# GpSimd waits for each group of four row scatters to land before it sends the next four

## Chip, cores and metric

One core of one Trainium2 chip. The time is the device time of one execution in microseconds (us); smaller is better. The kernel before took 1201.13 us, the median of three runs (1200.44, 1201.13, 1205.45).

## What is computed

Two transformer-like layers over 4096 tokens of width 256 (16 sequences of 256 steps). Cut to the parts that matter here:

```python
# layer 0: a recurrent scan, then a mixture of 8 experts (top 2), added to x
x = x + L0_ffn(L0_scan(cond_1024, x, ...), ...)
# layer 1, "cond": a shared gated network for every token,
# plus a mixture of 8 small experts, of which each token takes two
s      = sigmoid(x @ router_w.T + t_emb @ router_t_w.T)
idx    = top_k(s + router_bias, 2)
gates  = s[idx] / sum(s[idx])
shared = (silu(x @ sw1.T) * (x @ sw3.T)) @ sw2.T
routed = sum over the two choices of  gate * (gelu(x @ rw1[e].T) @ rw2[e].T)
c = (shared + routed) / 3
# layer 1, "ffn": a quantised network of width 1024 on c
x = x + ffn_quantised(c)
```

## The kernel before

The program has one core and five engines with an instruction queue each: TensorE (PE), VectorE (DVE), ScalarE (ACT), GpSimd (POOL) and SyncE (SP), which issues most DMAs. All waits are written out by hand as semaphore waits; each engine's order of work is fixed in its own function.

Three stages follow each other: the scan of layer 0 with its routing (0 to about 385 us), the experts of layer 0 (to about 765 us), and layer 1. Layer 1 begins with the "mixture" stage (770 to about 1090 us), which is the one that the change touches, and ends with the quantised network.

In the mixture stage the 4096 tokens are 32 tiles of 128, in 8 groups of 4 (`GROUPS`, `GT`). Two strands of work are interleaved on every engine:

- The shared network, cut into `UNITS * GROUPS` units. `shared(v)` in `mixture_pe` does the matmuls of one unit (24 of 128x256 or 512 columns in two units, 12 in an output unit; line 776 is the common matmul), `shared(v)` in `mixture_act` and `mixture_dve` the rest.
- The mixture of experts. Routing is done in three steps over groups 0-1, 2-3 and 4-7 (`STEP_GROUPS`). PE computes scores with matmuls of 8 columns (`router`, also line 776) and ranks (`mix_ranks`, L807, L811); DVE turns them into the slot of every token's two choices (`mix_route_op`); the last operation of a step writes `mslot_of` (L1130).

When the slots of a step are there, GpSimd sends the rows of its groups to their slots in HBM (`mixture_pool`, L1506 to L1517). For every group it loops over the two choices `k` and the four tiles `q` and issues one indirect DMA for each: 128 rows of 260 float32 words, scattered to `mrows` by `mslot_of[:, k, at]`. That makes 64 scatters, 8 a group. Each adds 16 to `moved[g // 2]`, so one semaphore collects 16 scatters of two groups. GpSimd does not wait for any of them.

SP waits for them (L1966 to L2004): it first writes padding rows behind each expert's last slot (`pad_rows_out`, L1971), waits for `moved[0]` to `moved[2]` (L2001), and then loads tile after tile of sorted rows (`load_rows_of`: L1990, L1992, L1995); only before tile 16 does it wait for `moved[3]` (L1979). There are 39 such tiles (`SLOT_TILES`), of 256 or 128 rows of one expert each. PE starts on them after unit 39 (`TILES_FROM` = 40) and does two or so units between two tiles: `tile_transposes` (L879), `tile_first`, `tile_second` (both L776). ACT applies the gelu (L1035), DVE multiplies by the gate and writes the output to one of three buffers (`tile_out`, L1250). GpSimd scatters these outputs to `mresults` (L1523), one or two scatters a tile, 71 in all, in its own order behind the 64 row scatters. `tile_out(n)` waits until the scatters of tile n - 3 have landed (`mstored`, L1249), because it reuses their buffer. Besides the row scatters, SP brings 2 MB of expert weights at the beginning of the stage (`rweights_d`, L1964).

Earlier in the program, GpSimd scatters rows of layer 0 (L1746) and expert results (L1776, accumulating).

Of the kernel before, what the change touches and what calls it, by code (L numbers as in the profile page):

```python
# [28 lines left out]
GT = 4  # L29
# [48 lines left out]

TAIL = 4
MROW = D + TAIL  # L80
STEP_GROUPS = (range(0, 2), range(2, 4), range(4, 8))
STEPS_M = len(STEP_GROUPS)
HALF_STEP = 2 * GT
STEP_TILES = max(len(g) for g in STEP_GROUPS) * GT
STEP_SLOTS = STEP_TILES // HALF_STEP * (HALF_STEP + 1)
# [60 lines left out]
def build_program(nc, zT, xn, h0T, WT, b_row, alphaT, gate_wT, gate_b, w1T, b1T, w2T, b2, rwT, rtwT, rbias,  # L146
                  sw1T, sw3T, sw2T, rw1T, rw2T, fw1n, fb1T, fw2n, fb2, const, pads_d, rows_d, results_d, mrows_d, mresults_d, rweights_d, out):
    ctx = ExitStack()
    with ctx:
# [3 lines left out]
        def sem(name):  # L153
            return ctx.enter_context(nc.semaphore(name))
# [13 lines left out]
        def carve(a):  # L168

            at = [0]  # L170

            def part(n, dt=F32):
                size = n if dt == F32 else n // 2
                piece = a[:, at[0]:at[0] + size]
                at[0] += size
                assert at[0] <= a.shape[-1], at
                return piece if dt == F32 else piece.bitcast(dt)
            return part
# [12 lines left out]
        hid1 = part(2 * HSC * GN, F16).rearrange("p (s c n) -> p s c n", s=2, c=HSC)  # L191
        xsn_flat = part(GROUPS // 2 * GT * MROW)
        yqn = xsn_flat.bitcast(BF16)
# [24 lines left out]
        xrow = [a.rearrange("p (b q n) -> p b q n", b=GROUPS // 2, q=GT)  # L218
                for a in (xsn_flat, work[:, 3072:3072 + GROUPS // 2 * GT * MROW])]
        part = carve(work[:])  # L220
# [35 lines left out]
        stage_flat = stage[:].rearrange("p b n -> p (b n)")  # L256
        mrow = xsn_flat[:, 0:ROW_BUFS * SQ * MROW].rearrange("p (b q n) -> p b q n", b=ROW_BUFS, q=SQ)
        part = carve(obuf_flat)
# [158 lines left out]
        moved = [sem(f"moved{i}") for i in range(GROUPS // 2)]  # L417
# [250 lines left out]
        def blocks_of(n):  # L668
            return 1 if is_half(n) else SQ
# [52 lines left out]
        def tiles_of(m):  # L722
            return len(STEP_GROUPS[m]) * GT

        def first_tile(m):
            return STEP_GROUPS[m][0] * GT

# [7 lines left out]
        def step_of(g):  # L735
            return next(m for m in range(STEPS_M) if g in STEP_GROUPS[m])

# [34 lines left out]
        def mixture_pe(pe):  # L772
# [20 lines left out]
            def router(g):  # L793
                pe.wait_ge(xs_T, 2 * g + 2)
                m = step_of(g)
                if m and g == STEP_GROUPS[m][0]:
                    pe.wait_ge(router_step, MIX_OPS * (m - 1) + 1)
# [708 lines left out]
        def mixture_pool(pool):  # L1506
            rows_flat = mrows_d.rearrange("r s n -> (r s) n")
            for g in range(GROUPS):
                pool.wait_ge(router_step, MIX_OPS * (step_of(g) + 1))
                pool.wait_ge(xn_lo, 2 * g + 2)  # L1510
                pool.wait_ge(tok_set, 1 + g // 4)
                for k in range(2):
                    for q in range(GT):
                        at = GT * g + q
                        pool.indirect_dma_start(out=rows_flat, in_=xrow[g // 4][:, g % 4, q], in_offset=None,
                                                out_offset=bass.IndirectOffsetOnAxis(ap=mslot_of[:, k, at:at + 1], axis=0))\
                            .then_inc(moved[g // 2], 16)  # L1517
            for n in range(SLOT_TILES):
                b = n % TILE_BUFS
                pool.wait_ge(mout_set, n + 1)  # L1520
                pool.wait_ge(mdest_set, n + 1)
                for q in range(blocks_of(n)):
                    pool.indirect_dma_start(out=mresults_d, in_=mout[:, b, q], in_offset=None,  # L1523
                                            out_offset=bass.IndirectOffsetOnAxis(ap=mdest[:, n % GATE_BUFS, q], axis=0))\
                        .then_inc(mstored[b], 16)
# [497 lines left out]
        def _(pool):  # L2023
# [26 lines left out]
            pool.memset(taken[:, E:], 0.0).then_inc(cst_ready, 1)  # L2050
            experts_pool(pool)
            mixture_pool(pool)
            ffn_pool(pool)

# [284 lines left out]
```

## Time and profile before

| | us |
|---|---|
| median of three runs | 1201.13 |
| lowest, highest | 1200.44, 1205.45 |
| the profiled execution's own time | 1205.19 |
| its span, first to last instruction | 1203.4 |
| PE busy | 993.2 (83%) |
| DVE busy | 794.1 (66%) |
| ACT busy | 529.9 (44%) |
| POOL busy | 371.9 (31%) |
| mean granted clock of PE | 0.799 |

Times inside the profile count from the start of the span. "Idle before" is the time for which an engine did nothing ahead of an instruction, with the instruction or transfer that released it; "issue" means that no wait shown by the profile explains it. Spans of POOL instructions are the time in which it writes the descriptors of a DMA, not the transfer itself. A row with x6 merges six instructions that follow each other.

### The profile page before, as it was taken

How to read it: one execution, taken by the hardware profiler on the slowest of the kernel's cores; microseconds unless marked ns; L12 is line 12 of the kernel's file. 1: busy time of each engine (PE TensorE's matmuls, PEld its weight loads, DVE VectorE, ACT ScalarE, POOL GpSimd, SP SyncE). 2: the span in 40 equal slices, each digit the busy share in tenths (PEclk: the TensorE clock that was granted, in tenths of full speed). 3: DMA queues.
4: the chain of work that ended last, by engine and by line, in shares of the span. 5: the costliest groups of instructions: out<-in, count | busy, mean ns of one | idle time of the engine just before them, and what ended most of it. 6: DMA issues, size and time to landing. Idle time of an engine off the chain costs nothing.

```text
span 1203.4 us, 29791 instructions
## 1 busy us (share of the span) xinstructions
PE 993.2 (83%) x9726; PEld 762.5 (63%) x9727; DVE 794.1 (66%) x2823; ACT 529.9 (44%) x1750; POOL 371.9 (31%) x414
## 2 busy tenths in 40 slices
PE   6777777777776999999999999765639887797898
PEld 5656656666565888888888888534315654473365
DVE  5676777776675768985555565354505765577988
ACT  4555555555554333333333343543115443434286
POOL 1002112111123566433333333155640555521000
PEclk6555555555556999999999999886859998898999
DMA  8213323233233468547444444452431565472024
GB/s 241 93 59 101 91 87 103 88 95 103 74 109 100 83 129 178 110 82 133 62 64 59 68 63 69 128 175 72 147 102 37 142 157 133 113 262 102 1 36 105
DMA packets 136266, 124.91 MB, mean 104 GB/s; under 512 B 80161, under 2 KB 115746, under 8 KB 135938
## 3 DMA queue, kind: packets, MB, share of 16 engines
q1 hardware_dynamic: 115010, 83.36, 26.6%
q0 software_dynamic: 21120, 39.77, 14.6%
q8 instruction: 80, 1.31, 0.4%
q14 instruction: 56, 0.46, 0.1%
HBM read 62.88 MB, written 56.87 MB: 100 GB/s over the span
## 4 chain that ended last, share of the span: by engine, by line
PE 54%; DVE 16%; issue 11%; ACT 10%; DMA 3%; POOL 3%; another core or an unknown queue 2%; SPq 0%; DVEq 0%; POOLq 0%; ACTq 0%
PE ps L1586 14%; PE ps L1596 14%; PE ps L2227 8%; PE ps L776 5%; DVE ps L2154 5%; PE ps L2232 5%; ACT work L2078 4%; ACT ps L2073 4%; POOL mresults L1523 3%; PE ps L1346 2%; PE ps L1351 2%; DVE imax L1437 2%; PE ps L2197 2%; PE ps L1317 2%
## 5 line engine op out<-in xcount | busy, mean ns | idle before, releaser
L1615 ACT ACTIVATE lane<-ps,b_now 128x256 f32<-128x256 f32 (+1 forms) x312 | 138.8, 454 | 244.3 <-PE ps L1586 229.6
L1586 PE MATMUL ps<-lane,W 128*128 128x256 f16 (+1 forms) x1872 | 199.1, 265 | 3.1 <-issue 2.0
L1596 PE MATMUL ps<-W,lane 128*128 x1704 | 192.9, 273 | 0.7 <-DVE lane L1694 0.5
L1586 PEld LDWEIGHTS ps<-lane,W 128*128 x1872 | 171.2, 98 | 27.0 <-issue 6.2
L1596 PEld LDWEIGHTS ps<-W,lane 128*128 128x128 f16 x1704 | 165.3, 98 | 22.2 <-issue 1.6
L1776 POOL DMA_INDIRECT results<-lane,dest x71 | 114.0, 1606 | 195.5 <-DVE lane L1680 139.4
L2227 PE MATMUL ps<-work 128*128 128x16 f16 x2048 | 98.7, 177 | 88.1 <-ACT work L2078 87.5
L2227 PEld LDWEIGHTS ps<-work 128*128 128x128 f16 x2048 | 76.0, 106 | 139.6 <-ACT work L2078 138.2
L1694 DVE TENSOR_TENSOR lane<-lane 128x256 f16<-128x256 f32 (+1 forms) x312 | 125.7, 403 | 10.8
L1746 POOL DMA_INDIRECT rows<-work,slot_of x64 | 63.2, 987 | 156.5 <-DVE ps L2154 152.6
L776 PE MATMUL ps<-W,work 128*128 128x512 f16 x384 | 103.3, 420 | 9.7 <-issue 8.6
L1692 DVE CAST lane<-lane 128x256 f16<-128x256 f32 (+1 forms) x312 | 91.8, 294 | 23.6 <-ACT lane L1615 20.1
L2197 PE MATMUL ps<-work 128*128 128x128 f32 x256 | 97.7, 487 | 5.8 <-DVE work L2118 4.7
L1523 POOL DMA_INDIRECT mresults<-lane,mdest x71 | 70.5, 992 | 99.4 <-DVE lane L1250 82.7
L2170 DVE TENSOR_TENSOR work<-ps,work 128x32 f16<-128x32 f32 x256 | 49.0, 191 | 78.3 <-ACT ps L2080 78.1
L2154 DVE TENSOR_TENSOR_SCAN ps<-ps,work 128x64 f32<-128x64 f32 x256 | 76.4, 298 | 32.0 <-ACT ps L2073 8.9
L2137 DVE SCALAR_TENSOR_TENSOR work<-ps,alpha,work 128x16 f32<-128x16 f32 x510 | 93.4, 225 | 0.0
L2073 ACT ACTIVATE ps<-ps 128x32 f32<-128x32 f32 x256 | 46.6, 182 | 95.7 <-PE ps L2232 94.8
L2078 ACT ACTIVATE work<-ps 128x32 f16<-128x32 f32 x256 | 50.5, 197 | 75.1 <-DVE ps L2154 61.4
L1680 DVE SCALAR_TENSOR_TENSOR lane<-ps,b_now 128x512 f32<-128x512 f32 (+1 forms) x39 | 25.1, 643 | 88.6 <-PE ps L1596 88.5
L2068 ACT ACTIVATE W<-stage 128x128 f16<-128x128 f32 x256 | 78.7, 308 | 0.2 <-DMA stage<-in_w2T 0.2
L776 PEld LDWEIGHTS ps<-W,work 128*128 128x128 f16 x384 | 39.3, 106 | 57.8 <-issue 26.0
(285 smaller groups left out, 1632.7 us busy)
## 6 DMA issues: line engine op xcount, KB each, us to landing
stage<-in_w1T SPq DMA_DIRECT2D x16, 512.0 KB, 3.9
stage<-in_w2T SPq DMA_DIRECT2D x16, 512.0 KB, 4.1
b_now<-in_b SPq DMA_DIRECT2D x39, 128.0 KB
W<-mrows SPq DMA_DIRECT2D x16, 260.0 KB
work<-in_zT SPq DMA_DIRECT2D x32, 128.0 KB, 2.2
results<-in_xn SPq DMA_DIRECT2D x32, 128.0 KB
W<-results SPq DMA_DIRECT2D x16, 256.0 KB, 3.8
W<-mresults SPq DMA_DIRECT2D x4, 1024.0 KB, 9.1
```

Of the source, the lines that this page charges most:

```text
L776: last = pe.matmul(dst, lhs(a, k), rhs(b, k), start=(n == 0 and k == ks[0]), stop=(n == 2 and k == ks[-1]))
L1523: pool.indirect_dma_start(out=mresults_d, in_=mout[:, b, q], in_offset=None, out_offset=bass.IndirectOffsetOnAxis(ap=mdest[:, n % GATE_BUF ...
L1586: last = pe.matmul(ps[:, f % 4, 0:wide], of_e(W1[:, bass.ds(e, 1), a, k, f * P:(f + 1) * P]), xrows[:, b, k], start=(i == 0 and k == 0), s ...
L1596: last = pe.matmul(ps[:, 4 + q, 0:D], hid[:, a, f, q * P:(q + 1) * P], of_e(W2[:, bass.ds(e, 1), b, f]), start=(i == 0 and f == 0), stop=( ...
L1615: act.activation(v4[:, f % 4, 0:wide], ps[:, f % 4, 0:wide], ACT.Relu, bias=b1_now[:, p, f:f + 1], scale=A_SCALE / W_SCALE).then_inc(l1_v, 1)
L1694: dve.tensor_tensor(lo, v, hi, ALU.subtract).then_inc(l1_hid, 1)
L1776: pool.indirect_dma_start(out=results_d, in_=obuf[:, p, q], in_offset=None, compute_op=ALU.add, out_offset=bass.IndirectOffsetOnAxis(ap=de ...
L2073: act.activation(gate[:, :, :, 1], ps[:, 2 * (j % 2):2 * (j % 2) + 2, c:c + BATCH], ACT.Tanh, scale=0.5 / PRE_SCALE).then_inc(gate_ready, 1)
L2078: act.activation(hring[:, j % 2, 0, :, c:c + BATCH], u[:, :, :, 1], ACT.Tanh, scale=0.5)\
L2154: dve.tensor_tensor_scan(ps[:, 5, 0:2 * DB], ps[:, 6, 0:2 * DB], zs[:, j % 2, s % STEPS_PER_TILE].rearrange("p c b v -> p (c b v)"), 0.0, ...
L2197: pe.matmul(dst, wz[:, k, cols], z[:, slot, k, :], start=(k == 0), stop=False, skip_group_check=True)
L2227: pe.matmul(ps[:, b + m, c:c + BATCH], w[:, k, m * P:(m + 1) * P], hring[:, prev, 0, k, pc:pc + BATCH], start=False, stop=False, skip_grou ...
```

## The change

A constant `PACE = 1`, and one wait in the loop over the choices. Groups of four scatters are counted as `2 * g + k`. Before each but the first, GpSimd waits until the group sent before it has landed completely: `sent` is the number of groups sent so far (with PACE = 1), every one has added 4 x 16 to its semaphore, and four of them share one semaphore.

```diff
 MROW = D + TAIL
+PACE = 1
 STEP_GROUPS = (range(0, 2), range(2, 4), range(4, 8))
...
                 pool.wait_ge(tok_set, 1 + g // 4)
                 for k in range(2):
+                    if 2 * g + k >= PACE:
+                        sent = 2 * g + k - PACE + 1
+                        pool.wait_ge(moved[(sent - 1) // 4], GT * 16 * ((sent - 1) % 4 + 1))
                     for q in range(GT):
                         at = GT * g + q
                         pool.indirect_dma_start(out=rows_flat, in_=xrow[g // 4][:, g % 4, q], in_offset=None,
```

Nothing else is changed.

## Rows read from the trace of the kernel before

**Rows 1.** The page: PE's busy tenths and granted clock in 40 slices of 30 us.
```profile
PE   6777777777776999999999999765639887797898
...
PEclk6555555555556999999999999886859998898999
```

**Rows 2.** Windows: stretch, its length, busy us (instructions) by engine, clock, DMA share, GB/s.
```profile
790.00:800.00 10.00, 5.29 (x81) 3.41 (x80) 2.59 (x5) 3.86 (x5) 7.67 (x8) 1.00 0.76 241
...
840.00:850.00 10.00, 10.00 (x79) 6.77 (x78) 8.83 (x36) 2.75 (x7) 0.97 (x1) 0.93 0.00 1
...
860.00:870.00 10.00, 4.64 (x30) 2.67 (x28) 0.69 (x1) 0.00 (x0) 7.58 (x8) 0.76 0.66 197
870.00:880.00 10.00, 1.49 (x4) 0.51 (x5) 0.00 (x0) 0.08 (x1) 7.75 (x8) 0.50 0.51 160
880.00:890.00 10.00, 1.24 (x4) 0.32 (x4) 0.00 (x0) 0.30 (x1) 7.67 (x8) 0.50 0.36 103
```

**Rows 3.** Timeline of PE: start, us, what [idle before it <- releaser].
```profile
801.79 2.74 PE L776 MATMUL ps<-W,work 128*128 128x512 f16 x6 [5.70 <-issue]
...
826.07 0.22 PE L776 MATMUL ps<-rw_s,W 128*128 128x8 f16 x3 [0.24 <-issue]
...
837.44 1.12 PE L776 MATMUL ps<-rw_s,W 128*128 128x8 f16 x36 [0.51 <-issue]
...
858.83 4.18 PE L776 MATMUL ps<-work,W 128*128 128x256 f16 x34 [1.31 <-issue]
...
884.11 0.37 PE L776 MATMUL ps<-work,W 128*128 128x256 f16 x1 [2.43 <-issue]
...
894.08 2.16 PE L776 MATMUL ps<-W,work 128*128 128x512 f16 x4 [1.72 <-issue]
```

**Rows 4.** Timeline of SP, 845 to 900.
```profile
852.21 19.93 SPq L1971 DMA_DIRECT2D mrows<-in_pads  x8
879.18 0.69 SPq L1995 DMA_DIRECT2D W<-mrows  x1
...
894.75 0.39 SPq L1995 DMA_DIRECT2D W<-mrows  x1
```

**Rows 5.** Timeline of POOL: first scatters of the three runs and the last.
```profile
789.18 1.18 POOL L1515 DMA_INDIRECT mrows<-W,mslot_of  x1 [21.76 <-DVE mslot_of L1130]
...
813.97 1.16 POOL L1515 DMA_INDIRECT mrows<-W,mslot_of  x1 [3.98 <-DVE mslot_of L1130]
...
834.44 0.97 POOL L1515 DMA_INDIRECT mrows<-W,mslot_of  x1 [0.30 <-issue]
848.96 0.97 POOL L1515 DMA_INDIRECT mrows<-work,mslot_of  x1 [13.54 <-DVE mslot_of L1130]
...
889.12 0.96 POOL L1515 DMA_INDIRECT mrows<-work,mslot_of  x1 [0.30 <-issue]
```

**Rows 6.** Timeline by engine: later runs of result scatters, and TensorE behind them.
```profile
951.62 0.84 PE L776 MATMUL ps<-W,lane 128*128 x6 [1.05 <-issue]
...
954.49 0.97 POOL L1523 DMA_INDIRECT mresults<-lane,mdest  x1 [2.06 <-DVE lane L1250]
...
961.31 0.97 POOL L1523 DMA_INDIRECT mresults<-lane,mdest  x1 [2.02 <-DVE lane L1250]
...
974.76 1.46 PE L776 MATMUL ps<-W,lane 128*128 x6 [4.23 <-DVE lane L1241]
```

**Rows 7.** The chain of waits: landings of single scatters, from their start.
```profile
765.86 3.84 DMA results<-lane,dest
...
1058.92 2.41 DMA mresults<-lane,mdest
```

**Rows 8.** Timeline: last slots written, the first tile, and the output of tile 3.
```profile
848.37 0.18 DVE L1130 CAST mslot_of<-W 128x32 uint32<-128x32 f32 x1
...
915.99 0.61 PE L879 MATMUL ps<-identh,W 128*128 128x128 f16 x8
...
938.50 0.69 DVE L1250 TENSOR_TENSOR lane<-ps,mgate 128x512 f32<-128x512 f32 x1 [1.83 <-PE ps L776]
```

## The prediction

> **What bounds the kernel now.** I began with the page: TensorE is busy for 83% of the span, but in its table of slices [rows 1] those between 782 and 902 us (the 27th to 30th of 40) show 6, 5, 6 and 3 tenths, and the granted clock falls to 6 and 5 in the second and fourth of them. The table of windows places this [rows 2]: between 860 and 890 us TensorE runs 38 matmuls where 840 to 850 alone holds 79, VectorE and ScalarE run almost nothing, and GpSimd alone goes on at its full pace of 8 scatters in 10 us. The DMA engines are busy for 0.36 to 0.66 of that time, so data movement is not what is short.
>
> TensorE's timeline shows the kind of stall [rows 3]. 34 matmuls take 4.18 us, and then single ones start 1.4 to 2.8 us apart until 894.08, each with "issue" behind it: no wait that the profile shows holds them. Between 826.07 and 837.44, 27 small matmuls trickle in the same way. In both places ScalarE and VectorE are short of work because TensorE is. SP, which shares no data with those matmuls, is held too: its eight pad loads take 19.93 us, and its first row load of 879.18 is followed by the next of its kind only at 894.75 [rows 4].
>
> GpSimd's timeline shows what goes on meanwhile [rows 5]. Three unbroken runs of the scatters that the change touches: 16 from 789.18, 16 from 813.97, 32 from 848.96 to 890.09, one each 1.27 us (0.97 of work, 0.30 between). The trickles begin some 11 to 14 us after a run has begun and end 2 to 4 us after its last scatter: 837.44 after 835.4, 894.08 after 890.09. The same shows later in small [rows 6]: GpSimd sends eight mixture results within 961.31 to 971.88, and TensorE then idles 4.23 us. Around four in a row with 2 us of pause on both sides (954.49 to 959.29) TensorE's matmuls follow each other closely. My reading is that a long unbroken run of indirect scatters starves the other sequencers, and that short runs with pauses do not. No row names the resource; the pattern alone carries this.
>
> Against it stands a rule of the Trainium skill: "Runtime: NRT & Kernel Launch", Instruction fetch mechanics, says that a sequencer fetches its next block of instructions by a DMA queue of its own while it executes the current one, mostly hidden. By that rule the standstill has another cause and stays. By it none of the gain below would come, and only the later end of GpSimd would be left; that is the slower rival.
>
> **The change, part by part.** Nothing is computed differently. *Added:* 15 waits on GpSimd, ahead of each group of four scatters but the first. All four must land, since every group adds 64 to its semaphore and none is sent beyond the one waited for. Behind the waits on GpSimd stand the later scatters, then the 71 scatters of mixture results. Who waits for GpSimd: SP (first row load after groups 0 to 11, tile 16's after all), and VectorE, which may write the output of tile 3 only when tile 0's two scatters have landed.
>
> *Price of one wait.* The rows of before show no pause between these scatters. The nearest is the same queue's landing of a row scatter of 128 rows: 2.41 us from its start [rows 7], that is 1.44 after its 0.97 of work. Restarting costs the 0.30 that is between them anyway. So a wait costs 1.44 us on GpSimd when nothing else is moving. Upper bound: the accumulating scatter with 3.84 us [rows 7], 1.6 of work in it, so 2.2. I take 1.44, since its size and its writing are nearly the same: 15 x 1.44 = 21.6 us.
>
> Some groups meet other traffic. The first is sent beside the 2 MB of weights from 791.5 (share 0.76 in 790 to 800 [rows 2]); I let it land by 800 to 801, about where TensorE comes back, not at 796: 5 more. Four groups run beside the pads (0.66), an estimate of 0.5 each, 2 in all. Together 21.6 + 7 = 28.6 us of added waiting.
>
> *What it fills.* GpSimd idles before this for slots: 3.98 and 13.54 us, of which 0.30 is normal [rows 5]: 16.9 us. The first is used up by the first groups. The second (slots at 848.37 [rows 8]) is used up too, if the slots come earlier; if not, GpSimd is there at 847 and loses 2. So the last scatter ends at 890.1 + 28.6 - 16.9 = 901.8, and 11.7 us later than before. Bounds: 895 (15 waits at 1.44 and no traffic beside them) to 913 (15 at 2.2 with the 7 us, less the same idle time).
>
> *What the pauses free.* A run is now 5.1 us long, with 1.74 of pause. If my reading is right, the 27 small matmuls from 826.07 take under 1 us, as the 36 after 837.44 did in 1.12, and everything behind them comes 10.5 us earlier; the slots of 848.37 as well. The trickle after the 34 matmuls is 14 more, which at their pace (4.18 over 34, 0.12) take 1.7 us: the next unit starts at 864.7 instead of 894.08, 29 us more. The standstill from 796.09 to 801.79 has the 2 MB transfer beside it, and I leave it. TensorE would come to the first mixture tile at 915.99 - 39.5 = 876.5 instead of 915.99 [rows 8].
>
> *What is late next.* Group 11 lands four groups ahead of the end: 901.8 - 4 x 6.53 + 1.44 = 877 us, so SP's first row load stays where it is (879.18 [rows 4]) and the first tile starts at about 881, which is 35 earlier. Outputs of tiles 0 to 2 are ready by 900. But GpSimd is free only at 901.8; it then sends tile 0 (two scatters, 2.5 us, landed 1.4 later), and tile 3's output follows at about 906. It was at 938.50 [rows 8]. So GpSimd is the new bound, and the gain there is 32 us. From here the order is as before, tile after tile at 3.8 us.
>
> *What I take off.* GpSimd now sends tiles 0 to 2 in one unbroken run, and a run of six to eight costs TensorE some 4 us [rows 6]; leftovers of starvation in the paced stretch: 2. Gain 32 - 6 = 26 us. The profiled execution took 1205.19 us with a span of 1203.4; the sum stands against it: 1179.2. It is 4.1 above the median of the three runs, 1201.13, and the forecast is for the median: **1175 us**. A difference counts from 0.5%, 6 us, which is what a measurement of this kernel tells from no change.
>
> **Rivals.**
> *Pauses help by half* (gain 6 to 18, 1183 to 1195). A pause of 1.74 us is shorter than the 2 to 4 us that the trickle outlived its run. For it: after six scatters in a row (944.48 to 952.43) TensorE idles for 1.05 us [rows 6]. Each of 15 pauses would then give only part back. Midpoint 12 us: 1189.
> *No change* (within 6 us). The starvation goes, but something else opens the tiles: SP's row loads behind the pads, or tile 3 behind GpSimd at its upper bound of 913 with traffic beside it. A later end at 913 alone would leave 21 of the 32 us, so several steps would have to miss; also the change might not do what it says. That the waits pass at once is excluded, as a landing takes 1.44 us and the pause is 0.30. About 1201.
> *Slower.* The trickle is not caused by the length of a run but lasts as long as scatters are being sent, and the pauses are too short for a recovery. It decides from the point at which recovery takes more than the 1.74 us. For it: the two recoveries above took 2.0 and 4.0 us. The rule on instruction fetch of the Trainium skill ("Runtime: NRT & Kernel Launch", above) speaks for it as well, since by it the scatters are not what holds the sequencers. Against it: a pause of 2.0 us gave TensorE full speed at 954 to 959. Then the standstill ends with GpSimd's last scatter, 11.7 us later, and the tiles with it: 1201.1 + 11.7 = 1213.
>
> **Chances.** The forecast (gain 18 to 35) 0.50; half 0.15; no change 0.15; slower 0.20. The likeliest case alone spans 1166 to 1183. The range for 8 in 10 reaches through the middle cases and into the slower one, 1166 to 1209: what is left out is the larger half of the slower case and a few in a hundred below. Faster by over 0.5%: 0.50 + 0.15 = 0.65; within: 0.15; slower: 0.20.
>
> **What the profile would show.** Right: GpSimd's scatters in fours with 1.7 to 1.8 us before each group, the last one ending near 902; matmuls without single starts 1.4 us apart in 820 to 900; windows of 860 to 890 with well over 38 matmuls and a clock near 1.0; the pads of SP in under 12 us; GpSimd's first result scatter straight behind the last row scatter. It would be wrong if the single starts are still there inside the groups of four, if a pause is over 3 us, or if TensorE now waits for the first row load well beyond 880.

## Result, and the profile after

The changed kernel takes 1188.76 us (median of ten runs, 1183.28 to 1192.93) against 1203.04 us for the kernel before (ten runs beside it, 1199.57 to 1207.67). The ratio is 0.9884, 95% interval 0.986 to 0.9907: faster by 14.3 us, in the forecast direction and inside the range, but little more than half of the forecast 26. The profiled execution took 1182.15 us with a span of 1180.3, 23.1 less than the span of before. It lies below all ten timed runs; the last experiment comes back to that.

The page, PE's busy tenths and granted clock by slice. The slices are those of [rows 1], now 29.5 us each:

```profile
PE   6777777777776999999999999976948787697898
...
PEclk9999999999999999999999999978978899998999
```

The 27th to 30th, with 6, 5, 6 and 3 tenths before, now read 7, 6, 9 and 4. The clock of slices 1 to 13 went from 5 and 6 to 9, but in 0 to 385 us PE is busy for the same time in both traces (289.39 and 289.49 us); it accounts for nothing here. The windows, in the columns of [rows 2]:

```profile
860.00:870.00 10.00, 7.99 (x60) 5.81 (x60) 2.96 (x5) 2.65 (x6) 5.21 (x6) 1.00 0.18 63
870.00:880.00 10.00, 0.00 (x0) 0.00 (x0) 0.00 (x0) 0.00 (x0) 6.45 (x7) 0.62 0.25 89
880.00:890.00 10.00, 2.92 (x16) 2.00 (x17) 0.52 (x3) 2.69 (x3) 3.88 (x4) 0.50 0.62 149
...
910.00:920.00 10.00, 5.64 (x35) 2.70 (x32) 0.00 (x0) 0.77 (x2) 6.69 (x7) 1.00 0.40 132
```

TensorE is still empty in 870 to 890, for another reason than before. Its timeline, in the columns of [rows 3]:

```profile
865.85 2.75 PE L777 MATMUL ps<-W,work 128*128 128x512 f16 x12
885.88 1.01 PE L880 MATMUL ps<-identh,W 128*128 128x128 f16 x8 [17.28 <-DMA W<-mrows]
...
889.34 4.53 PE L777 MATMUL ps<-W,work 128*128 128x512 f16 x12
...
911.73 0.60 PE L777 MATMUL ps<-W 128*128 128x256 f16 x4 [0.59 <-issue]
913.16 0.27 PE L777 MATMUL ps<-W 128*128 128x256 f16 x1 [0.83 <-issue]
```

The single starts of [rows 3] are gone. TensorE is through with the units ahead of the tiles at 868.6, and waits 17.28 us for the first tile's rows. While it idles the clock falls to 0.50, its lower level of 1.2 GHz: the twelve matmuls of 889.34 take 4.53 us, those of 865.85 had taken 2.75 at the full one. At 911 the trickle is back.

The slots of the second and the last step are written earlier than before. First VectorE's row of the kernel before for the second step (the last step's is 848.37 in [rows 8]), then both of the changed kernel:

```profile
813.52 0.17 DVE L1130 CAST mslot_of<-W 128x16 uint32<-128x16 f32 x1
```

```profile
807.01 0.17 DVE L1131 CAST mslot_of<-W 128x16 uint32<-128x16 f32 x1
833.55 0.25 DVE L1131 CAST mslot_of<-W 128x32 uint32<-128x32 f32 x1
```

SP, as in [rows 4], and GpSimd, as in [rows 5]; of its 15 pauses eight are shown, and the end:

```profile
837.42 10.20 SPq L1975 DMA_DIRECT2D mrows<-in_pads  x8
882.71 0.39 SPq L1999 DMA_DIRECT2D W<-mrows  x1
```

```profile
801.91 0.97 POOL L1519 DMA_INDIRECT mrows<-W,mslot_of  x1 [5.87 <-DMA mrows<-W,mslot_of]
809.03 1.40 POOL L1519 DMA_INDIRECT mrows<-W,mslot_of  x1 [2.27 <-DVE work L1148]
816.65 0.97 POOL L1519 DMA_INDIRECT mrows<-W,mslot_of  x1 [1.73 <-DMA mrows<-W,mslot_of]
823.74 0.97 POOL L1519 DMA_INDIRECT mrows<-W,mslot_of  x1 [2.29 <-DMA mrows<-W,mslot_of]
...
846.95 0.97 POOL L1519 DMA_INDIRECT mrows<-W,mslot_of  x1 [4.19 <-DMA mrows<-W,mslot_of]
...
874.96 0.97 POOL L1519 DMA_INDIRECT mrows<-work,mslot_of  x1 [1.79 <-DMA mrows<-work,mslot_of]
882.34 0.97 POOL L1519 DMA_INDIRECT mrows<-work,mslot_of  x1 [2.58 <-DMA mrows<-work,mslot_of]
891.67 0.97 POOL L1519 DMA_INDIRECT mrows<-work,mslot_of  x1 [4.53 <-DMA mrows<-work,mslot_of]
...
909.89 0.97 POOL L1519 DMA_INDIRECT mrows<-work,mslot_of  x1 [0.31 <-issue]
911.16 0.97 POOL L1527 DMA_INDIRECT mresults<-lane,mdest  x1 [0.30 <-issue]
...
1035.00 0.97 POOL L1527 DMA_INDIRECT mresults<-lane,mdest  x1 [0.30 <-issue]
```

Four of the pauses are 1.73 to 1.79 us, as forecast. The others are longer, and the last row scatter ends at 910.86 instead of 901.8. The six result scatters of tiles 0 to 2 follow without a gap, ten scatters in a row, and VectorE's timeline has the output of tile 3 only then (938.50 in [rows 8]):

```profile
920.31 0.69 DVE L1251 TENSOR_TENSOR lane<-ps,mgate 128x512 f32<-128x512 f32 x1 [10.79 <-remote]
```

### The profile page after: what moved, and what is told of

Same layout as the page of the kernel before. It is cut to its first block, busy times and chain, and to the rows that moved or that the text cites. A ratio compares the mean times of both kernels' runs of the same rounds, so it can differ in the third digit from the quotient of the medians.

```text
span 1180.3 us, 29798 instructions
## 1 busy us (share of the span) xinstructions
PE 991.0 (84%) x9726; PEld 763.0 (65%) x9727; DVE 794.4 (67%) x2823; ACT 530.7 (45%) x1750; POOL 372.9 (32%) x414
## 4 chain that ended last, share of the span: by engine, by line
PE 55%; DVE 15%; ACT 10%; issue 9%; POOL 5%; DMA 3%; another core or an unknown queue 2%; SPq 0%; DVEq 0%; POOLq 0%; ACTq 0%
PE ps L1590 14%; PE ps L1600 14%; PE ps L2231 8%; PE ps L777 6%; DVE ps L2158 5%; PE ps L2236 5%; ACT work L2082 4%; ACT ps L2077 4%; POOL mrows L1519 3%; DVE imax L1438 2%; PE ps L1347 2%; PE ps L1352 2%; PE ps L2201 2%; POOL mresults L1527 2%
## 5 line engine op out<-in xcount | busy, mean ns | idle before, releaser
L777 PE MATMUL ps<-W,work 128*128 128x512 f16 x384 | 99.6, 408 | 4.8 <-issue 3.9
L2182 DVE SCALAR_TENSOR_TENSOR W<-stage,W 128x128 f16<-128x128 f32 x256 | 71.9, 281 | 0.0
```

What stands on the lines that cost most here:

```text
L777: last = pe.matmul(dst, lhs(a, k), rhs(b, k), start=(n == 0 and k == ks[0]), stop=(n == 2 and k == ks[-1]))
```

## The experiments

Theory: a long unbroken run of scatters starves the other sequencers, a pause heals that, and the change pays for it with a later end of GpSimd. Rivals: it helps that rows have landed (fewer under way), or only the average rate counts. The kernel before ran at 1203.0 to 1204.8 us beside the first groups of experiments and at 1208.0 and 1210.3 beside again, delay5, spread3 and results, which ran on another chip; so ratios are compared.

| kernel | GpSimd between row scatters | median us | ratio (95%) |
|---|---|---|---|
| pace2 | at most 8 under way | 1203.21 | 1.001 (0.9983 to 1.0038) |
| spread1 | 0.33 us after each | 1207.39 | 1.0008 (0.9984 to 1.0032) |
| early | landings, groups 1 to 7 | 1192.03 | 0.99 (0.9867 to 0.9932) |
| the change | landings, all groups | 1188.76 | 0.9884 (0.986 to 0.9907) |
| again | the same | 1189.76 | 0.9848 (0.9798 to 0.9898) |
| late | landings, groups 9 to 15 | 1186.53 | 0.9856 (0.9802 to 0.9909) |
| delay11 | 2.42 us after each four | 1183.31 | 0.9816 (0.9782 to 0.985) |
| delay5 | 1.16 us after each four | 1184.26 | 0.9791 (0.9749 to 0.9833) |
| spread3 | 0.74 us after each | 1184.87 | 0.9791 (0.9743 to 0.984) |
| results | the change, and 0.53 us after each result scatter | 1183.08 | 0.9776 (0.9732 to 0.9821) |
| delay | 1.79 us after each four | 1173.32 | 0.9771 (0.9737 to 0.9805) |
| spread | 0.53 us after each | 1168.68 | 0.9725 (0.9692 to 0.9758) |
| spread_all | as spread, result scatters too | 1164.14 | 0.9654 (0.962 to 0.9687) |

The edits of pace2, delay, early, late and results are shown against the changed kernel; spread, spread1, spread3 and spread_all have none of its waits. Where nothing is waited for, GpSimd writes zeros to a small tile of its own, each write behind the one before (0.17 to 0.20 us a piece).

**pace2: bound what is under way, without a pause.**

```diff
-PACE = 1
+PACE = 2
...
-                        pool.wait_ge(moved[(sent - 1) // 4], GT * 16 * ((sent - 1) % 4 + 1))
+                        pool.wait_ge(moved[(2 * g + k) % PACE], GT * 16 * ((2 * g + k) // PACE))
```

The scatters and SP's waits count on the same two semaphores.

> One group more may be under way: GpSimd waits for the group before the last one (counted on two semaphores in turn, so that each wait has one meaning). A group takes 5.1 us to send and lands 1.4 us behind its last scatter, so by my theory (unbroken runs starve the other sequencers, and it is the pause that heals them) these waits pass at once, the runs of 16, 16 and 32 are back, TensorE trickles in 826 to 837 and 862 to 894 again, and the time is that of the kernel before, 1199 to 1206 us. The rival, that fewer scatters under way in the queue help (8 instead of up to 32), expects a gain as of the change, 1190 us or less.

No gain. The scatters follow each other at 0.30 us, but for two gaps of 1.30 and 0.70 us between groups and the 16.08 us for the last slots, and the standstill is as in [rows 2]; the windows:

```profile
860.00:870.00 10.00, 5.11 (x37) 3.57 (x38) 0.72 (x2) 0.00 (x0) 7.66 (x8) 0.89 0.73 218
870.00:880.00 10.00, 1.85 (x5) 0.50 (x5) 0.00 (x0) 0.00 (x0) 7.76 (x8) 0.50 0.45 140
880.00:890.00 10.00, 1.49 (x4) 0.34 (x4) 0.00 (x0) 0.38 (x1) 7.56 (x9) 0.50 0.38 129
```

So a bound of eight scatters under way is not what helps.

**delay: the pause without the wait.** `RESTS = 8`.

```diff
-                    if 2 * g + k >= PACE:
-                        sent = 2 * g + k - PACE + 1
-                        pool.wait_ge(moved[(sent - 1) // 4], GT * 16 * ((sent - 1) % 4 + 1))
+                    if 2 * g + k:
+                        for _ in range(RESTS):
+                            if rests:
+                                pool.wait_ge(rested, rests)
+                            pool.memset(rest[:], 0.0).then_inc(rested, 1)
+                            rests += 1
```

> No wait for a landing. Ahead of each group of four but the first GpSimd writes zeros to a spare tile of its own 8 times, each write waiting for the one before, an estimate of 1.7 to 2.2 us in all. Pause theory: as the changed kernel, 1183 to 1193 us, with TensorE busy in 820 to 870 without single starts. Rival (what counts is that a group has landed, so that its rows and descriptors are out of the way): the standstills are back and the time is 1200 us or more.

The measured time, 1173.32 us, is below both. Nothing has to land; the pause alone does it. GpSimd's timeline, and then TensorE's, which now waits 7.74 us for the first rows, not 17.28:

```profile
850.45 1.63 POOL L1522 MEMSET rest<- 128x64 f32 x8
852.23 0.98 POOL L1526 DMA_INDIRECT mrows<-work,mslot_of  x1 [0.15 <-POOL rest L1522]
...
896.69 0.97 POOL L1526 DMA_INDIRECT mrows<-work,mslot_of  x1 [0.30 <-issue]
```

```profile
876.70 1.01 PE L883 MATMUL ps<-identh,W 128*128 128x128 f16 x8 [7.74 <-DMA W<-mrows]
```

Every pause here is 1.78 to 1.87 us, about the 1.74 that the prediction had put on a wait. The row scatters end at 897.7, 13.2 us ahead of the change and 4.1 ahead of the forecast's 901.8. VectorE's fourth tile output, tile 3's, comes at 907.56 (forecast 906), and the median is 1173 (forecast 1175).

**delay11: the longer pause.** As delay, RESTS = 11.

> As the delay kernel with 11 writes instead of 8: the pause grows from 1.79 to an estimate of 2.4 us, the mean of the changed kernel's pauses, still with no wait for a landing. If the 15 us by which the changed kernel is behind the delay kernel are the longer pauses on GpSimd's path (15 x 0.6 = 9 us later there), this one takes 1181 to 1189 us. If the wait for the landing costs by itself, in another way than by its length, it stays at 1173 to 1177.

As the first half of this. The last row scatter, a row of GpSimd's timeline, ends at the change's time, and TensorE waits 17.71 us for the first rows as it does there:

```profile
909.48 0.97 POOL L1526 DMA_INDIRECT mrows<-work,mslot_of  x1 [0.30 <-issue]
```

12.8 us of later end cost 8.4 us of span (1170.9 to 1179.3) and 0.45% by the ratios. So the later end accounts for about 5 us. The change's ratio is 0.7% above this one's, that of its repetition 0.3% with overlapping intervals. Whether waiting for a landing costs something beyond its length stays open between 0 and some 8 us.

**spread and spread1: the same time in small pieces.** No waits; two writes (`RESTS = 2`), or one in spread1, behind every row scatter:

```diff
                             .then_inc(moved[g // 2], 16)
+                        for _ in range(RESTS):
+                            if rests:
+                                pool.wait_ge(rested, rests)
+                            pool.memset(rest[:], 0.0).then_inc(rested, 1)
+                            rests += 1
```

> The same writes spread evenly: two behind every row scatter, so the gap between two scatters grows from 0.30 to some 0.75 us, and no gap is as long as 1.7. Average-rate theory (the others starve because scatters are sent faster than something keeps up with): as the changed kernel or better, 1183 to 1193 us. Theory of the unbroken run in its narrow form (only a pause of over 1 us counts): the standstills stay and GpSimd ends later as well, 1201 to 1213 us.

> As the spread kernel, but with one short write behind every row scatter instead of two: by its rows (0.19 us a write, 0.15 to the next scatter) the gap grows from 0.30 to an estimate of only 0.35 us, and the 64 scatters are sent nearly as fast as before, 1.32 us each. Average-rate theory (the standstill comes when scatters are sent faster than one in about 1.3 to 1.5 us): the standstills are back for the most part, 1190 us or more. Rival (any instruction of another kind between two scatters is enough, whatever the rate): TensorE is busy as in the spread kernel, GpSimd ends some 8 us earlier, 1160 to 1169 us.

The spread kernel came out below its expectation: its gap is 0.53 us, not 0.75, and 1168.68 us is less than the 1183 to 1193 given. Its ratio is lower than those of all kernels that pause after four (the intervals of delay and delay5 overlap its own at their edges), so gaps over 1 us are not needed. One write does nothing at all: a scatter in 1.30 us leaves the trickle. TensorE's timeline in spread1, and then GpSimd's:

```profile
876.02 0.37 PE L780 MATMUL ps<-work,W 128*128 128x256 f16 x1 [2.42 <-issue]
877.43 0.37 PE L780 MATMUL ps<-work,W 128*128 128x256 f16 x1 [1.03 <-issue]
879.53 0.37 PE L780 MATMUL ps<-work,W 128*128 128x256 f16 x1 [1.73 <-issue]
```

```profile
864.39 0.17 POOL L1526 MEMSET rest<- 128x64 f32 x1
864.71 0.97 POOL L1520 DMA_INDIRECT mrows<-work,mslot_of  x1 [0.16 <-issue]
```

So 0.33 us between two scatters is as bad as 0.30, and 0.53 cures most of it. Another instruction between them is not enough; time is. TensorE in the spread kernel, for comparison:

```profile
822.59 0.28 PE L780 MATMUL ps<-rw_s,W 128*128 128x8 f16 x5 [0.33 <-issue]
823.31 0.34 PE L780 MATMUL ps<-rw_s,W 128*128 128x8 f16 x8 [0.44 <-issue]
...
825.58 5.76 PE L780 MATMUL ps<-work,W 128*128 128x256 f16 x36 [0.45 <-issue]
```

A mild form is left: five to eight small matmuls at a time where [rows 3] has three, and then 36 without a break.

**delay5 and spread3: average or pause, and too much of it.** RESTS = 5 in delay, RESTS = 3 in spread.

> As the delay kernel with 5 writes: the pause ahead of each group of four is an estimate of 1.2 us (1.79 with 8, less 3 x 0.205). One scatter in 1.49 us on average, the rate of the spread kernel (1.50), but in runs of four at 1.27. Average-rate theory: as the spread kernel, 1166 to 1173 us, GpSimd's last row scatter ends at about 890 to 894. Rival (a run of four has to be followed by a pause long enough for the others to recover, and 1.2 us is too short): single matmul starts are back in part and the time is 1180 us or more.

> Three writes behind each row scatter: the gap is an estimate of 0.73 us, one scatter in 1.70. If from here on every longer gap only makes GpSimd end later, its last row scatter ends 64 x 0.2 = 13 us later than in the spread kernel, at about 906, and the time is 1176 to 1184 us. If there is starvation left in the spread kernel that a longer gap cures, 1165 to 1171.

delay5 sends at the spread kernel's average rate (a scatter in 1.49 us) but in fours. Its ratio of 0.9791 is 1178.5 us for the 1203.6 of the spread kernel's group, which lies between the two branches, and its interval overlaps that of the spread kernel (0.9725) at the edge. Its trace leans to the rival's side: the trickle of 820 to 830 is stronger, and the last slots come at 843.90 against 838.6 in spread and 834.5 in spread_all, which spaces these scatters in the same way; 1.7 us of that lie ahead of the first scatter. That the average rate alone is not the whole rule is suggested by this, not shown. One row of its trickle, in TensorE's timeline:

```profile
827.19 0.17 PE L780 MATMUL ps<-rw_s,W 128*128 128x8 f16 x1 [0.45 <-issue]
```

spread3 starves least of all, its last slots are there at 829.8, and its ratio is still the higher one (the intervals overlap at their edges): GpSimd ends at 906.6, TensorE waits 17.63 us for the first rows. That is the other side of the bargain, as its expectation's first half had it (the ratio is 1178.5 us by the same reckoning, within the 1176 to 1184 given).

**early and late: which half of the waits gains.**

```diff
-                    if 2 * g + k >= PACE:
+                    if PACE <= 2 * g + k < 8:
```

and for late

```diff
-                    if 2 * g + k >= PACE:
+                    if 2 * g + k >= 8 + PACE:
```

> The waits stand ahead of groups 1 to 7 only (routing steps 0 and 1); the last 32 scatters are sent without a pause. If the stall of 860 to 890 is where the gain of the change lies, it is back here: the last slots come at about 847, GpSimd sends its 32 to about 888, and only the 2 us by which that is earlier than before are left, 1198 to 1202 us. If the gain came from the first two steps (10.5 us of TensorE's trickle in 826 to 837), it stays: 1192 us or less.

> The waits stand ahead of groups 9 to 15 only; steps 0 and 1 are sent without a pause, as before. The kernel with the waits of groups 1 to 7 alone gained 11.6 us though its stall of 858 to 893 stayed. If the two halves of the change gain by themselves and add up to its 14.3, this one gains 2 to 4: 1199 to 1201 us. If both cure the same time on the path, it gains 8 to 14: 1189 to 1195. In its trace I expect TensorE's trickle in 820 to 837 as before, no standstill in 860 to 890, and GpSimd's last row scatter at 890.1 + 7 x 2.4 = 907 us.

Early was a miss of my theory: its 1192.03 us is, but for 0.03, the time of the second branch, a gain of 1.0%, though the standstill of the last step is complete, in its windows:

```profile
870.00:880.00 10.00, 0.00 (x0) 0.00 (x0) 1.29 (x2) 1.11 (x2) 7.56 (x9) 0.55 0.39 127
880.00:890.00 10.00, 0.00 (x0) 0.00 (x0) 0.00 (x0) 0.00 (x0) 7.56 (x9) 0.50 0.45 133
```

TensorE had more of its units behind it when the standstill set in, and reached the first tile at 907.90 instead of 915.99. Late gains as much as the whole change (0.9856 against 0.9884, the intervals overlap) with the trickle of the first steps left as it was. Its 1186.53 us is below both branches of its expectation, and its last row scatter ends at 911.02 instead of 907. Its windows:

```profile
830.00:840.00 10.00, 3.87 (x52) 2.63 (x52) 0.82 (x4) 0.31 (x1) 4.45 (x5) 0.50 0.21 76
...
870.00:880.00 10.00, 9.19 (x64) 6.01 (x63) 4.52 (x8) 3.38 (x7) 4.91 (x6) 1.00 0.23 82
```

It comes to its first tile at 883.87 with 0.42 us of waiting, where the change waits 17.28. The gains of the halves (1.0% and 1.4%) don't add up to that of the change (1.2%): with both cured TensorE is early for rows that GpSimd sends late.

**results: the run of ten.** The waits kept, two writes behind each result scatter.

```diff
                         .then_inc(mstored[b], 16)
+                    for _ in range(RESTS):
+                        if rests:
+                            pool.wait_ge(rested, rests)
+                        pool.memset(rest[:], 0.0).then_inc(rested, 1)
+                        rests += 1
```

> The changed kernel, its waits kept, with two short writes behind every result scatter (gap 0.53 instead of 0.30). In the changed kernel ten scatters in a row (four of rows, six of results) stand against 36 of TensorE's matmuls with single starts in 911 to 920. If that run costs what the windows show, those starts go and the time is 4 to 9 us shorter than the changed kernel's 1188.8: 1180 to 1185. If not, 1186 to 1192.

The ratio falls from 0.9884 to 0.9776, and the intervals are apart (that of again, from fewer runs, overlaps). Against again and against the change that is 0.7% and 1.1%, some 9 and 13 us, at or above the 4 to 9 expected. Tile 3's output follows the last row scatter's end by 4.3 us here, and by 9.5 in the changed kernel; in late, however, it follows by 4.1 with the run unspaced. The starts of 911 to 916 are gone from TensorE's timeline; what is left there is one of 0.42 us and a wait for ScalarE, and 910 to 920 is busy for 6.48 us instead of 5.64:

```profile
912.06 2.75 PE L781 MATMUL ps<-W,work 128*128 128x512 f16 x12
914.65 0.60 PE L781 MATMUL ps<-W,lane 128*128 x4
915.67 0.39 PE L781 MATMUL ps<-W,lane 128*128 x2 [0.42 <-issue]
919.04 0.84 PE L781 MATMUL ps<-lane,W 128*128 128x256 f16 x6 [2.99 <-ACT lane L1030]
```

**spread_all: the best of both.** The spread kernel with the same two writes behind the result scatters.

> The spread kernel with two writes behind every result scatter too. If runs of six to ten result scatters cost TensorE time in 900 to 1040 as well, as the prediction had it (4 us for the first one), this gives 2 to 8 us over the spread kernel: 1161 to 1167 us. If those runs are covered by other work, or the 71 x 0.23 us more on GpSimd's path take it back, 1167 to 1175.

1164.14 us, the fastest, 3.5% below the kernel before; the interval is apart from that of spread. In 910 to 920 TensorE is busy for nearly nine tenths, by the windows:

```profile
910.00:920.00 10.00, 8.92 (x76) 6.11 (x73) 9.72 (x29) 6.07 (x13) 7.52 (x17) 1.00 0.75 168
```

**again: the change once more.** No edit.

> The changed kernel itself, unchanged, for a second profile: the profiled execution (1182.15 us) was faster than the ten timed ones (1183.3 to 1192.9, median 1188.8), so the profile shows 23 us of gain where the medians show 14. If the difference between executions arises in the mixture stage (the landings that GpSimd waits for), a usual execution of about 1189 us ends its row scatters later than 910.9 us by as much as its last result scatter is later than 1036. If it arises elsewhere, GpSimd's last row scatter ends at 911 to 912 again, and the few us are lost behind the stage or ahead of it.

The profiled execution took 1187.1 us, span 1185.3, 5.0 more than the first. Neither branch fits whole. The row scatters end at 909.03, even earlier. But the time is lost inside the stage, among the result scatters. TensorE's timeline:

```profile
910.85 0.22 PE L880 MATMUL ps<-identh,W 128*128 128x128 f16 x1 [0.52 <-issue]
911.57 0.23 PE L880 MATMUL ps<-identh,W 128*128 128x128 f16 x1 [0.51 <-issue]
913.01 0.27 PE L880 MATMUL ps<-identh,W 128*128 128x128 f16 x2 [1.22 <-issue]
915.14 0.67 PE L777 MATMUL ps<-W 128*128 128x256 f16 x3 [1.86 <-issue]
```

and GpSimd's last result scatter:

```profile
1040.82 0.97 POOL L1527 DMA_INDIRECT mresults<-lane,mdest  x1 [0.30 <-issue]
```

It is 5.8 us behind that of the first profile, which accounts for the 5.0. The run of ten starves TensorE harder here: 15 matmuls in 910 to 920, the first profile has 35. But tile 3's output, at 918.90, is still 1.4 us earlier than in the first profile; the time goes after it. TensorE's idle time with "issue" between 920 and 1045 is 7.8 us here and 7.9 in the first profile, its waits for VectorE 8.9 and 6.4. So what makes one execution slower than the other stays open. Nor is the spread of the times explained: the ten runs of the change lie within 9.7 us and the four of spread_all within 2.1, but the four of delay, with unspaced results, within 3.1 and the four of results, with spaced ones, within 5.5.

## Why the prediction was right, and where it was wrong

- **What starves whom: borne out.** Runs without pauses starve, pauses heal it. The pads take 10.20 us (under 12), TensorE runs 60 matmuls in 860 to 870 alone (38 before in 30 us), the last slots come at 833.6, 14.8 us earlier (forecast 10.5). Of these, 6.5 us are there at the second step's slots (807.01 against 813.52): they come from the standstill of 796.09 to 801.79, which the prediction put down to the 2 MB transfer and left. Early, with waits in the first steps, has these slots at 806.00, late, without, at 813.75. In its reading of [rows 3] the single starts are "1.4 to 2.8 us apart"; some are 0.7 apart and one 2.9. One small trickle is left at 820 to 822. The clock of 870 to 890 is 0.62 and 0.50, not near 1.0: TensorE has nothing to do there.
- **The rule of the Trainium skill.** "Runtime: NRT & Kernel Launch", Instruction fetch mechanics, has the fetch by a queue of its own mostly hidden; by that rule the standstill had another cause than the scatters and would have stayed. What is measured: 0.2 us more between scatters removes most of the standstill on TensorE, and the pads of SP fall from 19.93 us to 9.89 with it. In the standstill itself, 863 to 894 us, the trace of the kernel before has a single DMA transfer of the kind "instruction", 8 KB in 0.7 us, and the last one ahead of it, 16 KB at 860.88, took 0.9 us. So no such transfer is drawn out over the standstill; whether the request for one is held up, or something else, no run shows. So the rule itself is neither confirmed nor refuted; the conclusion drawn from it is refuted.
- **The price of a wait: the step that failed.** "15 x 1.44", and 7 us for traffic, made 28.6 us. The 15 pauses sum to 41.05 us, 36.6 over 0.30 each. Five ahead of a group's second choice, with little traffic beside them, take 9.03 (the forecast's 1.74 would make 8.7). Seven ahead of the first choice take 17.43, or 2.49 each, some 0.7 more. Those beside the pads and beside SP's row loads take 4.19 and 4.53, 5.2 over two of 1.74, where the estimate for traffic there was 2. The first takes 5.87, over 1.74 by 4.1, where 5 was put. So 8.0 us in waiting and a start 1.3 us later; the last row scatter ends 9.1 late, inside its bounds of 895 to 913. What that is worth the delay kernels show: with pauses of 1.8 us in place of the waits the ratio is 0.9771, where the forecast had 0.9783 (1175 to 1201.13), and with pauses of 2.42 us, whose last row scatter ends when the change's does, it is 0.9816. The later end is thus worth some 5 us of the miss; the 0.3 to 0.7% between delay11 and the change are not explained.
- **The first row load: mis-sized with it.** 882.71 instead of 879.18; the first tile at 885.88 instead of 881, on a slower clock. TensorE was ready even before the 876.5 of the forecast, which was worth nothing.
- **Tile 3 at 920.31 instead of 906.** 9.1 us are GpSimd's end; the other 5.2 lie behind the run of ten scatters. The prediction had seen a run there and taken 4 us for it, but the run is ten long, since the six result scatters stand directly behind four row scatters. That the run is the cause is borne out by results (4.3 us with it spaced) and not by late (4.1 us with it as it is). In the first profile the stage makes good: last result scatter 23.9 us earlier, tile 3's output 18.2. In the second profile it does not: 18.1 against 19.6.
- **Profile and median: off as well.** For the profiled execution the sum gave 1179.2, and it took 1182.15: 3 us off. That nearness is luck: tile 3 was 14.3 us later than forecast, and the stage behind it gained 4.9 us where the sum took 6 off. From there to the median the prediction took 4.1 us off, as for the kernel before; the median of the change lies 6.6 above its profiled execution instead. The second profile is nearer to its median. It has 19.6 of the 32.5 us at tile 3 (7.2 are GpSimd's end at 909.03, 5.7 lie behind the run of ten) and 18.1 at the end, where the sum had 26. From 18.1 to the 14.3 of the medians it is the distance of both profiles from their medians, 2.1 and 1.7 us, whose cause is open.
- **The rivals.** "Pauses help by half" has the right time by the wrong mechanism: a pause of 1.8 us cured nearly all. Slower did not come about: recovery within a pause is shown. What "no change" named, SP's first row load and a late GpSimd, is there, and takes a part of the gain, not all.

## What to carry to other kernels

When engines that share no data trickle along with "issue" ahead of every instruction while GpSimd sends indirect DMAs back to back, space those DMAs out. Find the gap by experiment, since too short does nothing and too long moves the bound to GpSimd; the time of whoever needs its last DMA is the price. A wait for a landing is a poor pause: it is longer than needed, and grows just where other traffic is. And when two stretches of the same stall are both removed, ask first whether the second gain is not the same time again.

## What the runs showed of the hardware that was not expected

- The effect is steep in the spacing: one scatter in 1.27 or 1.30 us starves (last slots at 848.4 and 850.6), one in 1.50 little (838.6 in spread, 834.5 in spread_all), one in 1.65, four at a time, about not at all (833.8).
- In the standstill the scatters themselves are not slowed. In the kernel before, 18 are sent from 864.92 to 886.57; the DMA packets of 13 of them have all ended 2.1 us after the scatter's start, those of the slowest 3.2 us after it. In the run of 813.97 to 835.41 it is 2.1 to 3.0 us.
- Waits that are already met seem to be free behind a running scatter, and not behind a short write. Ahead of a group's first choice stand three more of them. In the spread kernel, where they follow a write, the idle time there is often 0.61 us where it is 0.16 elsewhere. In the kernel before, where they follow a scatter, such gaps are 0.30 like all others, and in delay, where they follow a scatter and the writes come after them, these pauses are as long as the others. That the three waits are the cause is argued from the place, not tried.
- In the changed kernel the pauses ahead of a first choice are 0.7 us longer than the others. Most of that passes behind the landing: 0.8 us from the landing to the next scatter (822.95 to 823.74), where a second choice has 0.3 (816.38 to 816.65). The three waits stand ahead of the wait for the landing, as they stand ahead of the writes in delay, so they do not explain it; it stays open.
- "DMA: Bandwidth & Descriptors" of the Trainium skill, Anatomy of one DMA — SWDGE (gpsimd) path, gives 2.0 us plus the bytes at 436 GB/s. For 128 rows of 1024 bytes that is an estimate of 2.30 us. The trace of the kernel before agrees for a result scatter of that size, with 2.41 us in [rows 7].
